# Attention block on one core: the value's low and high half side by side, one 129-column matmul in place of two

## The chip, the core and the metric

The kernel runs on one core of one Trainium2 chip. TensorE (PE) multiplies, VectorE (DVE), ScalarE (ACT) and GpSimd (POOL) do the elementwise work, and SyncE (SP) issues the DMAs. The metric is the time of one execution on the device in microseconds. Times of single instructions come from one profiled execution.

## What is computed

16 images of 512 channels and 32 x 32 positions go through a group norm, an attention of 8 heads with 64 channels each over 1024 positions, and a projection with a residual:

```python
def qkv_attention(qkv, num_heads):
    B, C3, T = qkv.shape
    split = C3 // (3 * num_heads)
    q, k, v = jnp.split(qkv, 3, axis=1)
    scale = 1.0 / math.sqrt(math.sqrt(split))
    q = (q * scale).reshape(B * num_heads, split, T)
    k = (k * scale).reshape(B * num_heads, split, T)
    v = v.reshape(B * num_heads, split, T)
    w = jnp.einsum('bct,bcs->bts', q, k)
    w = jax.nn.softmax(w.astype(jnp.float32), axis=-1).astype(w.dtype)
    out = jnp.einsum('bts,bcs->bct', w, v)
    return out.reshape(B, -1, T)
...
xn = group_norm(xf, gamma, beta)
qkv = jnp.einsum('oc,bct->bot', w_qkv, xn) + b_qkv[None, :, None]
h = qkv_attention(qkv, NUM_HEADS)
h = jnp.einsum('oc,bct->bot', w_proj, h) + b_proj[None, :, None]
return (xn + h).reshape(b, c, *spatial)
```

The inputs and outputs are float32. The kernel keeps that precision on TensorE by writing each operand as a sum of two float16 numbers, a high and a low half, and adding three products: high x high, high x low and low x high.

## The kernel before

**Tiling.** The program is written out by hand for each engine; the order of each engine's instructions is that of its own loops, and semaphores join the engines. The outer loop runs over the 16 images, the next one over the 4 pairs of heads of an image. One pair is a `phase` of 16 steps: 2 halves of the queries (512 each) x 2 heads x 4 groups of two key tiles (128 keys each). `r` counts a phase's 8 rounds of two steps.

**A step.** On PE `score` (L934) forms the scores of two key tiles against 512 queries in the two banks of `sc`, 4 matmuls of 512 columns. ScalarE turns them into exponentials in `p32` (`numerators`, L519) and makes their high half `ph` (`high_numerators`, L526). The low half `pl` = `p32` - `ph` is formed on VectorE (L680), in steps 1, 5, 9 and 13 on GpSimd (L386). Two steps later PE's `weigh` (L950) multiplies the numerators with the values. The numerators are the weights that are loaded, 128 x 128 at a time; the values are what streams. `vh` holds the high half of the values, 64 channels and a column of ones behind them (the sum of the numerators comes out as a 65th column), `vl` the low half in a tensor of its own. For each of two key tiles and four query tiles of 128, `weigh` issues a matmul of 65 columns (`ph` with `vh`, L962) and one of 64 columns (`ph` with `vl`, L964) into the same columns of `o_acc`; then it waits for `pl` and issues eight of 65 columns (`pl` with `vh`, L970). `o_acc` is one bank; a query tile owns 65 of its columns, and 260 are in use.

**Between the steps.** After each `weigh` PE does half of a projection tile in the one bank `proj` (`tile`, L900): the q and k of the pair after next (r < 4), and for r >= 4 the output projection of the image before (pairs 0 and 1) or the values of the next image (pairs 2 and 3). Where there is no next image or no image before, the tile falls away. ScalarE takes the high half out of the bank (`qk_high` L498, `v_high` L503), VectorE the low half (`qk_lower` L637, `v_lower` L643); then PE may start the next tile in the bank (`bank_free`, L882). In every second step stand four matmuls for the row maxima (L925), which VectorE reduces (L663); the maxima of a pair go by DMA into `q_main` (`stack_max`), and the first scores of that pair wait for them.

**The end of a half head.** After four steps ScalarE copies `o_acc` into `att32` (`read_half`, L528 to L533); the next `weigh` with a new head waits for it. `read_half` stands in ScalarE's order between the exponential and the high half of an odd step (rounds 2, 4, 6 and 0 of the next pair). After two heads VectorE inverts the sums (`invert`, L687), and GpSimd's `finish_half` (L427) waits for the inverse, scales the rows and splits them into `att_qh` and `att_ql` (L436, L438, L440). SP then transposes both by DMA (`turn_half`); in the same queue stand the loads of the next pair's operands and the maxima. For the very last half VectorE does this work (`finish_last`, L731).

## Time and profile before

| | us |
|---|---|
| median of 3 runs | 3364.99 |
| lowest and highest run | 3363.41, 3367.25 |
| the profiled execution, around it all | 3364.95 |
| its span, first to last instruction | 3362.8 |

The page of the profile gives the busy time of each engine and, in 40 slices, the granted clock of TensorE. PE stands for matmuls, PEld for weight loads that run beside them. The end of a matmul in the trace is modelled: a matmul of 65 columns has a length of 0.19 us there and the next starts 0.03 us later. So the distance from start to start is what is read. Other views are the groups of instructions by line, the instructions in order of time, the list of who waited for whom, and the chain of work that ended last.

### The profile page before, as it was taken

The page shows a single profiled execution, that of the slowest core. Times are in us where ns is not written, and L with a number is a line of the kernel's source. Part 1 is how long each engine was busy: PE and PEld are TensorE (multiplying, and loading weights), DVE is VectorE, ACT ScalarE, POOL GpSimd, SP SyncE. Part 2 cuts the span into 40 slices and gives each one's busy share as a digit, 9 for nine tenths or more (in the row PEclk, how much of TensorE's full clock was granted, in tenths as well). Part 3 has the DMA queues.
Part 4 walks back from the last instruction along what each step waited for, and adds up shares of the span by engine and source line. Part 5 has one row for each costly group of instructions (what it writes and reads, how often), then busy time and mean ns, then how long its engine had stood idle before and what let it go on. Part 6 is the DMA issues. An engine that isn't in the chain of part 4 may idle for free.

```text
span 3362.8 us, 86283 instructions
## 1 busy us (share of the span) xinstructions
PE 3314.4 (99%) x37040; PEld 1775.3 (53%) x37040; DVE 2627.5 (78%) x2290; ACT 2455.4 (73%) x2766; POOL 1506.7 (45%) x1009
## 2 busy tenths in 40 slices
PE   7999999999999999999999999999999999999998
PEld 2455555555555555555555555555555555555554
DVE  6878778787787877878787787877878778787775
ACT  3777777777777777777777777777777777777776
POOL 0533636345363544635435354353534536345452
PEclk9999999999999999999999999999999999999999
DMA  3123232241321323313223222223223232241221
GB/s 123 39 55 89 64 89 63 53 108 49 86 76 44 108 60 74 86 47 90 64 73 83 70 74 61 78 75 87 58 59 94 63 86 64 52 111 48 59 81 47
DMA packets 250366, 242.87 MB, mean 72 GB/s; under 512 B 159360, under 2 KB 159360, under 8 KB 249984
## 3 DMA queue, kind: packets, MB, share of 16 engines
q1 hardware_dynamic: 249984, 237.36, 27.7%
q8 instruction: 291, 4.77, 0.6%
q14 instruction: 91, 0.75, 0.1%
HBM read 69.22 MB, written 33.55 MB: 31 GB/s over the span
## 4 chain that ended last, share of the span: by engine, by line
PE 97%; DVE 1%; ACT 1%; issue 1%; POOL 0%; DMA 0%; SPq 0%; DVEq 0%; POOLq 0%; ACTq 0%
PE sc L946 13%; PE sc L947 13%; PE proj L853 13%; PE proj L855 13%; PE proj L854 13%; PE o_acc L962 9%; PE side L925 8%; PE o_acc L970 7%; PE o_acc L964 7%; ACT p L519 1%; PE sc L853 1%; PE sc L854 1%; PE sc L855 1%; DVE max_all L663 0%; PE side L931 0%
## 5 line engine op out<-in xcount | busy, mean ns | idle before, releaser
L519 ACT ACTIVATE p<-sc 128x1024 f32<-128x1024 f32 x1024 | 1048.0, 1023 | 806.6 <-PE sc L947 794.3
L386 POOL TENSOR_TENSOR pl<-p,ph 128x1024 f16<-128x1024 f32 x252 | 539.0, 2139 | 1561.9 <-ACT ph L526 1412.4
L663 DVE TENSOR_REDUCE max_all<-side 128x2 f32<-128x2048 f32 x512 | 1169.8, 2285 | 43.7 <-PE side L925 40.9
L526 ACT ACTIVATE ph<-p 128x1024 f16<-128x1024 f32 x1024 | 1082.4, 1057 | 24.5
L680 DVE TENSOR_TENSOR pl<-p,ph 128x1024 f16<-128x1024 f32 x772 | 1024.4, 1327 | 19.7 <-ACT ph L526 19.7
L946 PE MATMUL sc<-q_cross,k_cross 128*128 128x512 f16 x2048 | 777.4, 380 | 15.4 <-ACT p L519 13.8
L947 PE MATMUL sc<-q_main,k_main 65*128 65x512 f16 x2048 | 779.3, 381 | 0.0
L962 PEld LDWEIGHTS o_acc<-vh,ph 128*128 128x128 f16 x8192 | 542.9, 98 | 277.0 <-issue 211.6
L962 PE MATMUL o_acc<-vh,ph 128*128 128x65 f16 x8192 | 634.0, 194 | 0.5 <-ACT ph L526 0.5
L964 PE MATMUL o_acc<-vl,ph 128*128 128x64 f16 x8192 | 628.5, 193 | 0.0
L964 PEld LDWEIGHTS o_acc<-vl,ph 128*128 128x128 f16 x8192 | 531.1, 98 | 62.6
L637 DVE SCALAR_TENSOR_TENSOR nat_l<-proj,bq,nat_h 128x512 f16<-128x512 f32 x248 | 186.2, 751 | 373.9 <-ACT nat_h L498 373.9
L970 PE MATMUL o_acc<-vh,pl 128*128 128x65 f16 x8192 | 415.5, 193 | 0.8 <-DVE pl L680 0.6
L855 PE MATMUL proj<-xh,wq_l 128*128 128x512 f16 x992 | 375.9, 379 | 0.0
L854 PE MATMUL proj<-xl,wq_h 128*128 128x512 f16 x992 | 375.5, 379 | 0.0
L853 PE MATMUL proj<-xh,wq_h 128*128 128x512 f16 x992 | 375.3, 378 | 0.0
L946 PEld LDWEIGHTS sc<-q_cross,k_cross 128*128 128x128 f16 x2048 | 204.1, 100 | 253.4 <-ACT p L519 16.9
L947 PEld LDWEIGHTS sc<-q_main,k_main 65*128 65x128 f16 x2048 | 200.5, 98 | 231.0 <-issue 0.6
L970 PEld LDWEIGHTS o_acc<-vh,pl 128*128 128x128 f16 x8192 | 316.1, 98 | 1.2 <-DVE pl L680 1.2
L925 PE MATMUL side<-nat_h 64*128 64x512 f16 x2048 | 310.8, 382 | 0.8 <-DVE max_all L663 0.7
L436 POOL TENSOR_TENSOR att_qh<-att,inv_sum 128x512 f16<-128x512 f32 x127 | 235.9, 1858 | 161.2 <-DVE inv_sum L687 161.2
L643 DVE TENSOR_TENSOR vl<-proj,vh 128x512 f16<-128x512 f32 x121 | 83.7, 692 | 178.2 <-ACT vh L503 178.2
(130 smaller groups left out, 3358.6 us busy)
## 6 DMA issues: line engine op xcount, KB each, us to landing
x_sb<-x SPq DMA_DIRECT2D x64, 512.0 KB, 5.8
stage<-x SPq DMA_DIRECT2D x120, 256.0 KB, 5.1
y<-stage SPq DMA_DIRECT2D x120, 256.0 KB, 2.0
q_cross<-nat_h SPq DMA_DIRECT2D x128, 128.0 KB, 2.3
q_cross<-nat_l SPq DMA_DIRECT2D x128, 128.0 KB, 2.3
k_cross<-nat_l SPq DMA_DIRECT2D x128, 128.0 KB, 2.4
k_cross<-nat_h SPq DMA_DIRECT2D x128, 128.0 KB, 2.3
q_main<-nat_h SPq DMA_DIRECT2D x128, 128.0 KB, 2.4
```

Source lines behind the costliest of these rows:

```text
L519: nc.scalar.activation(p32[:, s % 2, :, :], sc[:, :, :], ACT.Exp, scale=1.0 / MS).then_inc(exp_done, 1)
L526: nc.scalar.activation(ph[:, s % RING, :, :], p32[:, s % 2, :, :], ACT.Copy).then_inc(ph_done, 1)
L663: nc.vector.tensor_reduce(max_all[:, :, n], side[:, :, :, :].rearrange("p h k t -> p h (k t)"), axis=AX.X, op=ALU.max).then_inc(max_reduce ...
L680: nc.vector.tensor_tensor(pl[:, s % RING, :, :], p32[:, s % 2, :, :], ph[:, s % RING, :, :], ALU.subtract).then_inc(pl_done, 1)
L853: mm(bank, wh, mh, start=c == 0, stop=False)
L854: mm(bank, wh, ml, start=False, stop=False)
L855: last = mm(bank, wl, mh, start=False, stop=c == CT - 1)
L946: mm(sc[:, k, :], k_cross[:, par, h, keys], q_cross[:, par, h, queries], start=True, stop=False)
L947: last = mm(sc[:, k, :], k_main[:, par, h, keys], q_main[:, par, h, queries], start=False, stop=True)
L962: mm(o_acc[:, n * OW:(n + 1) * OW], ph[:, s % RING, k, queries], vh[:, vpar, st + k, head, 0:OW], start=st + k == 0 and n == 0, stop=False ...
L964: mm(o_acc[:, n * OW:n * OW + D], ph[:, s % RING, k, queries], vl[:, vpar, st + k, head, :], start=False, stop=False, skip_group_check=True)
L970: last = mm(o_acc[:, n * OW:(n + 1) * OW], pl[:, s % RING, k, queries], vh[:, vpar, st + k, head, 0:OW], start=False, stop=st + k == KT - ...
```

## The change

The high and the low half of the values move into one tensor `v`. For each head a row holds 64 low columns, 64 high columns, and the ones (`VW` is 130). For query tiles 1, 2 and 3 one matmul of 129 columns multiplies `ph` with low, high and ones at once. Its output has the low products in 64 columns of their own, to the left of the tile's 65: tile `n` owns the columns from `129 n` for its sums, and its low products stand in the 64 columns before these. Tile 0 has no room to its left and keeps its two matmuls of 65 and 64 columns. The matmuls with `pl` stay as they are, in the new places. `o_acc` is now used over 452 columns (`ACC` = 3 x 129 + 65), and `read_half` copies 452 instead of 260. The low products are added afterwards in `att32`: a new tensor_tensor of 2 x 3 x 64 elements a partition, on GpSimd at the head of `finish_half` (127 times) and on VectorE in `finish_last` (once). GpSimd's addition waits for the copy (`half_read`), and the scaling behind it waits for the addition (`att_summed`) and for the inverse, as before.

```diff
-VW = D + 2
+VW = 2 * D + 2
 OW = D + 1
+WIDE = 2 * D + 1
...
-        vh = sb("vh", [P, 2, KT, HEADS, VW], f16)
-        vl = sb("vl", [P, 2, KT, HEADS, D], f16)
+        v = sb("v", [P, 2, KT, HEADS, VW], f16)
...
-        att32 = sb("att32", [P, 2, 2, QB, OW], f32)
+        att32 = sb("att32", [P, 2, 2, QB, WIDE], f32)
...
+        ACC = (QB - 1) * WIDE + OW
...
                 low = att_ql[:, u, :, :, :].rearrange("t n h d -> t h n d")
+                pool.wait_ge(half_read, 4 * g + 2 * u + 2)
+                tt(att32[:, u, :, 1:QB, 0:D], att32[:, u, :, 1:QB, 0:D], att32[:, u, :, 0:QB - 1, OW:WIDE],
+                   ALU.add).then_inc(att_summed, 1)
+                pool.wait_ge(att_summed, 2 * g + u + 1)
                 pool.wait_ge(inv_done, 2 * g + u + 1)
...
-                nc.scalar.activation(vh[:, vpar, st, :, 0:D], by_head(bank[:, :]), ACT.Copy).then_inc(v_hi, 1)
+                nc.scalar.activation(v[:, vpar, st, :, D:2 * D], by_head(bank[:, :]), ACT.Copy).then_inc(v_hi, 1)
...
-                nc.scalar.activation(att32[:, u, h, :, :].rearrange("t n w -> t (n w)"), o_acc[:, 0:QB * OW],
+                nc.scalar.activation(att32[:, u, h, :, :].rearrange("t n w -> t (n w)")[:, 0:ACC], o_acc[:, 0:ACC],
                                      ACT.Copy).then_inc(half_read, 1)
...
-                nc.vector.tensor_tensor(vl[:, vpar, st, :, :], by_head(bank[:, :]), vh[:, vpar, st, :, 0:D],
+                nc.vector.tensor_tensor(v[:, vpar, st, :, 0:D], by_head(bank[:, :]), v[:, vpar, st, :, D:2 * D],
                                         ALU.subtract).then_inc(v_low, 1)
...
                 for k in range(2):
-                    for n in range(QB):
+                    values = v[:, vpar, st + k, head, :]
+                    mm(o_acc[:, 0:OW], ph[:, s % RING, k, 0:P], values[:, D:WIDE],
+                       start=st + k == 0, stop=False, skip_group_check=True)
+                    mm(o_acc[:, 0:D], ph[:, s % RING, k, 0:P], values[:, 0:D],
+                       start=False, stop=False, skip_group_check=True)
+                    for n in range(1, QB):
                         queries = slice(n * P, (n + 1) * P)
-                        mm(o_acc[:, n * OW:(n + 1) * OW], ph[:, s % RING, k, queries], vh[:, vpar, st + k, head, 0:OW],
-                           start=st + k == 0 and n == 0, stop=False, skip_group_check=True)
-                        mm(o_acc[:, n * OW:n * OW + D], ph[:, s % RING, k, queries], vl[:, vpar, st + k, head, :],
+                        mm(o_acc[:, n * WIDE - D:n * WIDE + OW], ph[:, s % RING, k, queries], values[:, 0:WIDE],
                            start=False, stop=False, skip_group_check=True)
...
-                        last = mm(o_acc[:, n * OW:(n + 1) * OW], pl[:, s % RING, k, queries],
-                                  vh[:, vpar, st + k, head, 0:OW], start=False,
+                        last = mm(o_acc[:, n * WIDE:n * WIDE + OW], pl[:, s % RING, k, queries],
+                                  v[:, vpar, st + k, head, D:WIDE], start=False,
                                   stop=st + k == KT - 1 and n == QB - 1, skip_group_check=True)
```

On PE, at the end of one `weigh` and the start of a tile of the next values, this stood before. A row is a line of the code, the operation, what it writes and reads, the output's shape, and in brackets the semaphores it waits for. The pair of L962 and L964 stands eight times in a row, and the last one is shown:

```order
L962 MATMUL o_acc<-vh,ph 128x65
L964 MATMUL o_acc<-vl,ph 128x64
L970 MATMUL o_acc<-vh,pl 128x65 [waits pl_done]
L970 MATMUL o_acc<-vh,pl 128x65 x7
L853 MATMUL proj<-xh,wq_h 128x512 [waits v_low]
L854 MATMUL proj<-xl,wq_h 128x512
L855 MATMUL proj<-xh,wq_l 128x512
```

Now, for the second key tile of a step (the first key tile has the same first three rows ahead of these):

```order
L972 MATMUL o_acc<-v,ph 128x65
L974 MATMUL o_acc<-v,ph 128x64
L978 MATMUL o_acc<-v,ph 128x129 x3
L984 MATMUL o_acc<-v,pl 128x65 [waits pl_done]
L984 MATMUL o_acc<-v,pl 128x65 x7
```

A step has 6 matmuls fewer, 10 instead of 16 ahead of the wait for `pl`; what it waits for and what stands behind it is unchanged. In the whole program 6144 of 37040 matmuls go.

On GpSimd, between two low halves of the numerators, `finish_half` of a first half (u = 0) stood so before:

```order
L386 TENSOR_TENSOR pl<-p,ph 128x1024 [waits pv_done,ph_done] x2
L436 TENSOR_TENSOR att_qh<-att,inv_sum 128x2x4x64 [waits att_turned0,inv_done]
L438 TENSOR_TENSOR att<-att,inv_sum 128x8x64 [waits att_hi]
L440 TENSOR_TENSOR att_ql<-att,att_qh 128x2x4x64 [waits att_scaled]
L386 TENSOR_TENSOR pl<-p,ph 128x1024 [waits pv_done,ph_done] x2
```

and now it stands so:

```order
L390 TENSOR_TENSOR pl<-p,ph 128x1024 [waits pv_done,ph_done] x2
L438 TENSOR_TENSOR att<-att 128x2x3x64 [waits half_read]
L444 TENSOR_TENSOR att_qh<-att,inv_sum 128x2x4x64 [waits att_turned0,inv_done,att_summed]
L446 TENSOR_TENSOR att<-att,inv_sum 128x8x64 [waits att_hi]
L448 TENSOR_TENSOR att_ql<-att,att_qh 128x2x4x64 [waits att_scaled]
L390 TENSOR_TENSOR pl<-p,ph 128x1024 [waits pv_done,ph_done] x2
```

The addition stands ahead of the three old operations, with a wait for the copy, and everything behind it in GpSimd's queue stays in its order.

## Rows read from the trace of the kernel before

**Rows 1.** The page: busy time of each engine; TensorE's granted clock in 40 slices
```profile
PE 3314.4 (99%) x37040; PEld 1775.3 (53%) x37040; DVE 2627.5 (78%) x2290; ACT 2455.4 (73%) x2766; POOL 1506.7 (45%) x1009
...
PEclk9999999999999999999999999999999999999999
```

**Rows 2.** The page: the chain that ended last, share by engine
```profile
PE 97%; DVE 1%; ACT 1%; issue 1%; POOL 0%; DMA 0%; SPq 0%; DVEq 0%; POOLq 0%; ACTq 0%
```

**Rows 3.** PE in time order: start us, length us, engine, line, operation
```profile
1503.71 0.19 PE L962 MATMUL o_acc<-vh,ph 128*128 128x65 f16 x1
...
1504.18 0.41 PE L970 MATMUL o_acc<-vh,pl 128*128 128x65 f16 x8
...
1507.33 0.20 PE L962 MATMUL o_acc<-vh,ph 128*128 128x65 f16 x1
...
1507.83 0.40 PE L970 MATMUL o_acc<-vh,pl 128*128 128x65 f16 x8
1508.07 0.38 PE L853 MATMUL proj<-wq_h,xh 128*128 128x512 f16 x1
...
1509.36 0.38 PE L946 MATMUL sc<-q_cross,k_cross 128*128 128x512 f16 x1
...
1510.23 0.19 PE L962 MATMUL o_acc<-vh,ph 128*128 128x65 f16 x1
...
1510.71 0.40 PE L970 MATMUL o_acc<-vh,pl 128*128 128x65 f16 x8
```

**Rows 4.** Groups by line: busy us, mean ns of one, idle before
```profile
L962 PEld LDWEIGHTS o_acc<-vh,ph 128*128 128x128 f16 x8192 | 542.9, 98 | 277.0 <-issue 211.6 <-ACT ph L526 2.7
...
L438 POOL TENSOR_TENSOR att<-att,inv_sum 128x512 f32<-128x512 f32 x127 | 136.6, 1076 | 10.0
...
L532 ACT ACTIVATE att<-o_acc 128x260 f32<-128x260 f32 x256 | 97.8, 382 | 1.8 <-PE o_acc L970 1.8
...
L503 ACT ACTIVATE vh<-proj 128x512 f16<-128x512 f32 x121 | 72.2, 597 | 2.5 <-PE proj L855 2.5
```

**Rows 5.** Time order, eighth image, pair 0: ACT, DVE, then PE
```profile
1529.70 1.02 ACT L519 ACTIVATE p<-sc 128x1024 f32<-128x1024 f32 x1 [1.43 <-PE sc L947]
1530.62 0.38 ACT L532 ACTIVATE att<-o_acc 128x260 f32<-128x260 f32 x1
...
1531.84 0.69 ACT L498 ACTIVATE nat_h<-proj,bq 128x512 f16<-128x512 f32 x1
...
1532.56 0.75 DVE L637 SCALAR_TENSOR_TENSOR nat_l<-proj,bq,nat_h 128x512 f16<-128x512 f32 x1 [1.07 <-ACT nat_h L498]
...
1531.53 0.38 PE L946 MATMUL sc<-q_cross,k_cross 128*128 128x512 f16 x1
...
1533.77 0.38 PE L853 MATMUL proj<-xh,wq_h 128*128 128x512 f16 x1
```

**Rows 6.** PE's waits (us, times, longest); ACT in the last pair
```profile
PE sc L946 <- ACT p L519: 13.8, 31, 1.2
...
3330.70 1.02 ACT L519 ACTIVATE p<-sc 128x1024 f32<-128x1024 f32 x1
...
3331.89 1.06 ACT L526 ACTIVATE ph<-p 128x1024 f16<-128x1024 f32 x1
...
3332.86 1.02 ACT L519 ACTIVATE p<-sc 128x1024 f32<-128x1024 f32 x1
```

**Rows 7.** The chain in time order, last image, pair 2 to 3
```profile
3293.28 1.90 POOL att L438
...
3301.56 0.38 PE sc L946
```

**Rows 8.** GpSimd's wait for the inverse; POOL, PE in pair 1
```profile
POOL att_qh L436 <- DVE inv_sum L687: 161.2, 97, 12.2
...
1584.03 2.13 POOL L386 TENSOR_TENSOR pl<-p,ph 128x1024 f16<-128x1024 f32 x1
...
1588.17 0.40 PE L970 MATMUL o_acc<-vh,pl 128*128 128x65 f16 x8
```

More of the change, by code:

```diff
@@ L194, in attention_block_kernel @@
         att_turned = [sem(f"att_turned{u}") for u in range(2)]
+        att_summed = sem("att_summed")
         att_scaled = sem("att_scaled")
@@ L604, in _ @@
         def _(dve):
-            nc.vector.memset(vh[:, :, :, :, D:VW], 1.0).then_inc(rows_ready, 1)
+            nc.vector.memset(v[:, :, :, :, 2 * D:VW], 1.0).then_inc(rows_ready, 1)
             def gn_stats(nb, n):
@@ L737, in finish_last @@
                 dve.wait_ge(att_lo, 2 * LAST + 1)
+                tt(att32[:, 1, :, 1:QB, 0:D], att32[:, 1, :, 1:QB, 0:D], att32[:, 1, :, 0:QB - 1, OW:WIDE],
+                   ALU.add).then_inc(att_summed, 1)
+                dve.wait_ge(att_summed, 2 * LAST + 2)
                 dve.wait_ge(att_turned[1], TURNED * LAST)
```

## The prediction

> **What bounds the kernel now.** I read the page first. TensorE is busy in 3314.4 us, 99% of the span, ScalarE in 73%, GpSimd in 45%, and the granted clock is full in every slice [rows 1]; the chain that ended last lies on PE for 97% of the span [rows 2]. A busy share alone proves little, since the ends of matmuls are modelled, so the second view is PE in order of time: start follows start without a gap [rows 3]. The third is the list of waits: PE waited for ScalarE's exponentials 31 times, 13.8 us together [rows 6], the longest entry of PE in that list. So the time is the sum of PE's start-to-start distances, and a change counts if it shortens one, or if another engine becomes late.
>
> Not all of the program is like that. The projection tiles are missing in pairs 0 and 1 of the first image from r=4 on (16 steps) and in pairs 2 and 3 of the last image (32 steps). There an exponential, the next scores and the next exponential follow each other, 2.16 us a step (3330.70 to 3332.86), and the 24 matmuls of the weighting lie beside the exponential [rows 6]. What PE saves in these 48 steps I count at nothing. 976 of 1024 steps are left.
>
> **The merged matmuls.** For each of the two key tiles of a step, three pairs of 65 and 64 columns become three matmuls of 129. The columns stay the same (8 times 64.5 = 516; 65 + 64 + 3 x 129 = 516), and so do the 8 matmuls with pl. What goes is 6 matmuls a step, with 6 weight loads. What one is worth depends on the part of the distance that doesn't grow with the columns.
> - Narrow: three blocks of 16 matmuls (65 and 64 in turn) take 0.47, 0.50 and 0.48 us from the first start to that of the first matmul with pl [rows 3], 30.2 ns each. Over all 1024 such blocks it is 30.4 ns; I take 30.3, 60.6 a pair. At 2.4 GHz, the level of the granted clock here [rows 1], 64.5 columns are 26.9 ns, so 3.4 ns lie on top.
> - Wide: the ten 512-column matmuls from 1508.07 to 1510.23 take 216.0 ns each [rows 3]; the columns are 213.3, so 2.7 lie on top. The first six alone are 215.0, with 1.7 on top.
> - No 129-column matmul is in the trace. 129 columns are 53.75 ns. With 2.7 on top it is 56.4; bounds are 57.2 (the narrow ones' 3.4 on top) and 55.4 (1.7). I take 56.4, because the blocks differ by up to 2 ns a matmul (29.4 to 31.3), which looks like an occasional hitch when a weight load of 98 ns [rows 4] has to be started every 30 ns; at 56 ns there is more room. A pair saves 4.2 ns, bounds 3.4 and 5.2.
>
> 976 x 6 = 5856 pairs x 4.2 ns = **24.6 us**; bounds 19.9 and 30.5.
>
> The Trainium skill, page "TensorE: Matmul & The Clock Gate", section "Wait — 56ns, not 53.3ns?", puts the fixed part at about 2.5 ns whatever the width. By that estimate a pair would save only 2.5 ns, 14.6 us in all. The narrow blocks measure more than it allows (30.3 ns, not 29.4), so the trace agrees for the wide ones and not for the narrow ones.
>
> **ScalarE's copy of the accumulator** (L532) grows from 260 to 452 columns. 260 take 382 ns and 512 (L503, also a plain copy out of PSUM) take 597 [rows 4]: 0.853 ns a column, so 546 ns, 164 more, 256 times, 42 us of ScalarE's time. Behind it in ScalarE's queue stand the high copy of the numerators and the high half of the next projection tile. Who waits for that? The tightest place is the one `proj` bank: around step 5 of a pair 0 (eighth image). The copy of the accumulator starts at 1530.62, the tile's high half at 1531.84, VectorE's low half at 1532.56 to 1533.31, and PE takes the bank again at 1533.77: 0.46 us to spare [rows 5]. 0.16 of it goes to the copy and 0.03 to PE, which comes sooner; 0.27 stays. The scores wait for the exponential before the copy, with 0.81 us to spare (1530.72 to 1531.53) [rows 5]. So nothing is lost in the 976 steps. In the 48 others ScalarE stands level with the chain: in the step of 3330.70 its last copy ends about when the next exponential may begin [rows 6]. 12 copies lie there; 0 to 2.0 us, I take 1.0.
>
> **GpSimd's new addition**, 127 times, and once on VectorE. It is 384 elements a partition; L438 does 512 in 1076 ns on average [rows 4], so 0.8 us, and L438 took 1.90 in the last image, where a VectorE operation on SBUF ran beside it [rows 7], so up to 0.8 more. It waits for the copy rather than the inverse, and GpSimd stood 161.2 us, 97 times, waiting for that inverse [rows 8], 1.66 us a time: most additions fit in there. Where no idle stands ahead of them, in pair 1 with the normalisation, the next thing in the queue is the low half of step 5, 1584.03 to 1586.16, which PE wants at 1588.17 [rows 8]: 2.0 us to spare against at most 1.6. Behind the addition also come the transposes on SP's queue. Only once does somebody wait for these: before pair 3 of the last image, the finishing (att at 3293.28), the transposes, the maxima's DMA behind them, then the scores at 3301.56 [rows 7]. The addition can begin while the inverse is still awaited; 0 to 1.6 us, I take 0.6. The last addition, on VectorE (0.4 to 0.6 us), is under the four output tiles of the first half, which PE works off meanwhile. The layout of v (130 elements from head to head) costs nothing that I see: 65 columns at a step of 66 and 64 columns at a step of 64 already run in the same blocks at one pace [rows 3].
>
> **Sum.** 24.6 - 1.0 - 0.6 = 23.0 us less. The profiled execution took 3364.95 us around its span of 3362.8; the median of the three runs is 3364.99, so no correction. Forecast: **3342.0 us**. About 0.2%, 6.7 us, is what a measurement can tell from no change.
>
> **Rivals.**
> A, only the wide ones' fixed part goes. The hitches of the narrow ones don't hang on their number and stay in the stream; a pair then saves 2.7 ns. For it: the hitch is unexplained. Against it: ten 512-column matmuls in a row show none of it. 2.7 ns x 5856 = 15.8, less 1.6 to 3.7: 3351 to 3353. Chance 0.13.
>
> B, the additions disturb VectorE. They run against the low halves (L680) on SBUF, both get longer, and VectorE comes late to the `proj` bank. For it: L438 at 1.90 instead of 1.08. Against it: VectorE stood 1.07 us idle before L637 in the tight place [rows 5]. It would have to lose 1.07 and the 0.27 left, and 0.18 more at each of 127 additions to cancel 23 us: about 3360 to 3370. Chance 0.08.
>
> C, slower: the weight loads come to light behind 129-column matmuls. A load takes 98 ns [rows 4], and it is hidden behind narrow and 512-column matmuls alike; if a 129-column one could not run beside the next load, its distance would be 98 instead of the pair's 60.6. 5856 x 37.4 = 219 us, 3583. It turns to a loss from 60.6 ns a matmul. Against it speaks every block in [rows 3]. Chance 0.04. The same page, section "Back-to-back issue gap", gives about 81 ns a matmul for streams of loads and 128-column matmuls; by that estimate 5856 x 20.4 = 119 us would be lost, 3484. It says about 131 for 512 columns, and the trace has 216, so I don't lean on it.
>
> D, slower: ScalarE's longer copy costs far more than its columns. Only above 0.43 us extra would the `proj` bank be late; some 180 tiles follow such a copy, so from about 0.6 us extra (a copy of 1.0 us) the kernel gets slower; at 0.8 extra it is 3342 + 180 x 0.37 = 3409. Against it: 1024 columns take L519 1.02 us [rows 5]. Chance 0.02.
>
> **Chances and range.** Forecast (3335.5 to 3347) 0.70, A 0.13, B 0.08, C 0.04, D 0.02; 0.03 is for more gain than the bounds. The range takes the forecast's bounds (30.5 with nothing lost gives 3334.5; I stop at 3335.5) and goes up to 3353, the end of A, and leaves 0.17 out. Faster 0.86, the same 0.08 (B), slower 0.06 (C, D).
>
> **What would show it.** The three 129-column matmuls start 56 to 57 ns apart; the 16-matmul blocks of 0.48 us become 10 matmuls in 0.46, and a step is 25 ns shorter (a phase of 51.5 us about 51.1). The copy stands at 546 ns, the addition at 0.8 us, mostly in GpSimd's former wait for the inverse. PE's waits grow by less than 3 us. It is wrong if the 129s are over 58 ns apart, or if `proj` matmuls start to wait for VectorE in the list of waits.

## The result and the profile after

The changed kernel takes **3346.23 us** (median of 6 runs, 3344.54 to 3346.81) against 3364.94 (6 runs, 3363.36 to 3367.25) of the kernel before on the same chip: ratio 0.9945, 95% interval 0.9935 to 0.9955. It is 18.7 us faster; 23.0 were forecast, and the time lies in the range. The profiled executions have spans of 3342.9 and 3362.8 us, 19.9 apart.

From the page of the changed kernel, the rows that answer to [rows 1] and [rows 2]:

```profile
PE 3291.6 (98%) x30896; PEld 1753.6 (52%) x30896; DVE 2635.3 (79%) x2291; ACT 2478.6 (74%) x2766; POOL 1657.8 (50%) x1136
...
PEclk9999999999999999999999999999999999999999
...
PE 96%; DVE 1%; ACT 1%; issue 1%; POOL 0%; DMA 0%; SPq 0%; ACTq 0%; DVEq 0%; POOLq 0%
```

6144 matmuls and as many weight loads are gone. TensorE still is the chain, ScalarE has 23 us more to do, GpSimd 151 and VectorE 8. The groups by line (busy us, mean ns of one, idle before) answer to [rows 4]:

```profile
L978 PEld LDWEIGHTS o_acc<-v,ph 128*128 128x128 f16 x6144 | 377.9, 97 | 0.0
...
L540 ACT ACTIVATE att<-o_acc 128x452 f32<-128x452 f32 x256 | 138.8, 542 | 1.8 <-PE o_acc L984 1.8
...
L438 POOL TENSOR_TENSOR att<-att 128x384 f32<-128x384 f32 x127 | 141.8, 1116 | 16.8 <-ACT att L540 16.8
```

The copy takes 542 ns (546 forecast), the addition 1116 in the mean (800 forecast); most of the 127 additions take 1000, fifteen take longer, up to 1992. PE in order of time (start us, length us, engine, line, operation), one step, answers to [rows 3]:

```profile
1506.68 0.19 PE L972 MATMUL o_acc<-v,ph 128*128 128x65 f16 x1
1506.71 0.19 PE L974 MATMUL o_acc<-v,ph 128*128 128x64 f16 x1
1506.74 0.33 PE L978 MATMUL o_acc<-v,ph 128*128 128x129 f16 x3
1506.90 0.19 PE L972 MATMUL o_acc<-v,ph 128*128 128x65 f16 x1
1506.93 0.19 PE L974 MATMUL o_acc<-v,ph 128*128 128x64 f16 x1
1506.97 0.33 PE L978 MATMUL o_acc<-v,ph 128*128 128x129 f16 x3
1507.13 0.41 PE L984 MATMUL o_acc<-v,pl 128*128 128x65 f16 x8
1507.38 0.38 PE L864 MATMUL proj<-xh,wq_h 128*128 128x512 f16 x1
```

The ten matmuls ahead of the low ones take 0.45 us (1506.68 to 1507.13). Over the steady part of the trace one 129-column matmul starts 55.9 ns after the other (56.0 if the third of each three is counted too, behind which a narrow one comes). The waits of PE (us in total, times, longest) answer to [rows 6]:

```profile
PE sc L957 <- ACT p L527: 15.5, 31, 1.2
...
PE o_acc L984 <- DVE pl L688: 0.8, 2, 0.6
```

**Where the time went.** I read the start of the first score matmul of a step in both traces. Between step 64 (the second image begins) and step 960 (pair 0 of the last image) lie 896 steps with all their work; I call them the steady steps. Before:

```profile
275.17 0.38 PE L946 MATMUL sc<-q_cross,k_cross 128*128 128x512 f16 x1
...
3161.69 0.38 PE L946 MATMUL sc<-q_cross,k_cross 128*128 128x512 f16 x1
```

After:

```profile
273.25 0.38 PE L957 MATMUL sc<-q_cross,k_cross 128*128 128x512 f16 x1
...
3141.01 0.38 PE L957 MATMUL sc<-q_cross,k_cross 128*128 128x512 f16 x1
```

| stretch | before, us | after, us | difference |
|---|---|---|---|
| up to the first score | 76.54 | 76.06 | -0.5 |
| first image (64 steps) | 198.63 | 197.19 | -1.4 |
| steady (896 steps) | 2886.52 | 2867.76 | -18.8 |
| last image, pairs 0 and 1 | 102.94 | 102.28 | -0.7 |
| last image, pairs 2 and 3, up to the first score of the last step | 69.31 | 70.75 | +1.4 |
| from there to the end | 28.9 | 28.9 | 0.0 |

So a steady step is 20.9 ns shorter. A block is what one `weigh` issues, 24 or 18 matmuls, from its first start to that of the matmul behind it. It stands either behind a score or behind the four matmuls for the row maxima (a maxima pass). Mean over the steady steps, half of them of either kind, the start-to-start distances in the block say where the difference lies:

| in a steady block, ns | before | after | difference |
|---|---|---|---|
| the six merged pairs | 358.9 | 335.8 | -23.1 (3.85 a pair) |
| the two pairs that stay 65 and 64 columns | 126.3 | 129.0 | **+2.7** |
| the eight low ones | 243.6 | 242.5 | -1.1 |
| outside the block | 2492.8 | 2493.3 | +0.5 |

Behind a maxima pass alone the six pairs give 24.3 and the two that stay lose 4.0; behind a score it is 21.7 and 1.4. The forecast had put the pairs that stay, and the new place of v, at nothing; the loss needed an explanation.

### The profile page after: what moved, and what is told of

It is laid out like the page before. It is cut to its first block, busy times and chain, and to the rows that moved or that the text cites. A ratio compares the mean times of both kernels' runs of the same rounds, so it can differ in the third digit from the quotient of the medians.

```text
span 3342.9 us, 74125 instructions
## 1 busy us (share of the span) xinstructions
PE 3291.6 (98%) x30896; PEld 1753.6 (52%) x30896; DVE 2635.3 (79%) x2291; ACT 2478.6 (74%) x2766; POOL 1657.8 (50%) x1136
## 4 chain that ended last, share of the span: by engine, by line
PE 96%; DVE 1%; ACT 1%; issue 1%; POOL 0%; DMA 0%; SPq 0%; ACTq 0%; DVEq 0%; POOLq 0%
PE sc L957 13%; PE sc L958 13%; PE proj L864 13%; PE proj L866 13%; PE proj L865 13%; PE o_acc L978 10%; PE side L936 8%; PE o_acc L984 7%; PE o_acc L972 3%; PE o_acc L974 2%; ACT p L527 1%; PE sc L864 1%; PE sc L866 1%; PE sc L865 1%; DVE max_all L671 0%
## 5 line engine op out<-in xcount | busy, mean ns | idle before, releaser
L688 DVE TENSOR_TENSOR pl<-p,ph 128x1024 f16<-128x1024 f32 x772 | 1035.1, 1341 | 19.2 <-ACT ph L534 19.2
L957 PE MATMUL sc<-q_cross,k_cross 128*128 128x512 f16 x2048 | 777.1, 379 | 17.2 <-ACT p L527 15.5
L978 PE MATMUL o_acc<-v,ph 128*128 128x129 f16 x6144 | 574.9, 219 | 0.0
L984 PE MATMUL o_acc<-v,pl 128*128 128x65 f16 x8192 | 414.6, 193 | 1.1 <-DVE pl L688 0.8
L972 PE MATMUL o_acc<-v,ph 128*128 128x65 f16 x2048 | 400.7, 196 | 0.5 <-ACT ph L534 0.5
L974 PE MATMUL o_acc<-v,ph 128*128 128x64 f16 x2048 | 395.9, 193 | 0.0
L978 PEld LDWEIGHTS o_acc<-v,ph 128*128 128x128 f16 x6144 | 377.9, 97 | 0.0
L972 PEld LDWEIGHTS o_acc<-v,ph 128*128 128x128 f16 x2048 | 198.9, 97 | 276.6 <-issue 211.2
L984 PEld LDWEIGHTS o_acc<-v,pl 128*128 128x128 f16 x8192 | 342.5, 97 | 1.8 <-DVE pl L688 1.8
L957 PEld LDWEIGHTS sc<-q_cross,k_cross 128*128 128x128 f16 x2048 | 204.1, 100 | 255.0 <-ACT p L527 18.7
L444 POOL TENSOR_TENSOR att_qh<-att,inv_sum 128x512 f16<-128x512 f32 x127 | 212.0, 1670 | 54.5 <-POOL att L438 49.1
```

Of the source, the lines that this page charges most:

```text
L688: nc.vector.tensor_tensor(pl[:, s % RING, :, :], p32[:, s % 2, :, :], ph[:, s % RING, :, :], ALU.subtract).then_inc(pl_done, 1)
L957: mm(sc[:, k, :], k_cross[:, par, h, keys], q_cross[:, par, h, queries], start=True, stop=False)
L972: mm(o_acc[:, 0:OW], ph[:, s % RING, k, 0:P], values[:, D:WIDE], start=st + k == 0, stop=False, skip_group_check=True)
L978: mm(o_acc[:, n * WIDE - D:n * WIDE + OW], ph[:, s % RING, k, queries], values[:, 0:WIDE], start=False, stop=False, skip_group_check=True)
L984: last = mm(o_acc[:, n * WIDE:n * WIDE + OW], pl[:, s % RING, k, queries], v[:, vpar, st + k, head, D:WIDE], start=False, stop=st + k == K ...
```

## Experiments

**A unit.** The trace stamps starts in whole ns. But the mean of one place of the block, over the steady steps of one head behind a score, or behind a maxima pass, lies for most places within 0.1 ns of a whole multiple of 0.83 ns, which is the period of 1.2 GHz (the granted clock is full in these stretches, which is 2.4). I call it a tick. Of matmuls that wait for nothing, 64 columns take 34 ticks (28.3 ns), 65 take 35 (29.2), 129 take 67 (55.8): half the columns, rounded up, plus 2. Beyond that, every few matmuls, one starts 1 to 8 ticks late, and the first distance of a block is 4 ticks longer behind a score and some 12 behind a maxima pass. These are the "hitches" of the forecast; below I call them extras. Where a place is said to have a number of ticks, it is such a mean.

**Theory and rivals.** The forecast's theory was that extras belong to narrow matmuls, which come too fast for their weight loads, and that a 129-column one has room. Against it: the extras come with the number of matmuls, whatever their width; or they come of something in the new layout. The first four runs change the order, undo the merging alone, and take the addition away.

### The order of the matmuls

```diff
+                    def wide(n):
+                        mm(o_acc[:, n * WIDE - D:n * WIDE + OW], ph[:, s % RING, k, n * P:(n + 1) * P],
+                           values[:, 0:WIDE], start=False, stop=False, skip_group_check=True)
                     mm(o_acc[:, 0:OW], ph[:, s % RING, k, 0:P], values[:, D:WIDE],
                        start=st + k == 0, stop=False, skip_group_check=True)
+                    wide(1)
                     mm(o_acc[:, 0:D], ph[:, s % RING, k, 0:P], values[:, 0:D],
                        start=False, stop=False, skip_group_check=True)
-                    for n in range(1, QB):
...
+                    wide(2)
+                    wide(3)
```

> Same as the changed kernel, only the order inside a weigh block differs: per key tile 65, 129, 64, 129, 129 columns instead of 65, 64, 129, 129, 129. Theory 1 (the changed kernel's trace shows an extra 4 ns nearly always at the second narrow matmul of a run, 33 ns instead of 29, and none at a single one after a wide one): lone narrow matmuls cost 29 ns, a step gets 3.5 ns (after scores) to 9.4 ns (after a maxima pass) shorter, 6.5 on average x 976 = 6.3 us; 3346.2 - 6.3 = 3339.9. Theory 2 (a fixed price for every switch from wide to narrow): five switches a step instead of three, 8 ns more, 3354. Theory 3 (the 64 columns pay because they add onto the columns written just before): the pair is apart, so as theory 1, 3340.

Measured: 3346.73 us (ratio 0.9946, 0.9934 to 0.9958). Its steady steps:

```profile
274.98 0.38 PE L957 MATMUL sc<-q_cross,k_cross 128*128 128x512 f16 x1
...
3142.74 0.38 PE L957 MATMUL sc<-q_cross,k_cross 128*128 128x512 f16 x1
```

2867.76 us, the same as the changed kernel to 0.01. The narrow matmuls had 129-column ones between them, and the extras didn't go: the extra that had stood on the 64-column matmul now stood on the 129-column one beside it, with the same 7 ticks where the head is 0 or 4. Neither the gain nor the loss that was thought possible came.

In the second one all six 129-column matmuls stand first, and then the four narrow ones and the eight low ones in a row:

```diff
                 for k in range(2):
                     values = v[:, vpar, st + k, head, :]
-                    mm(o_acc[:, 0:OW], ph[:, s % RING, k, 0:P], values[:, D:WIDE],
-                       start=st + k == 0, stop=False, skip_group_check=True)
-                    mm(o_acc[:, 0:D], ph[:, s % RING, k, 0:P], values[:, 0:D],
-                       start=False, stop=False, skip_group_check=True)
                     for n in range(1, QB):
...
+                for k in range(2):
+                    values = v[:, vpar, st + k, head, :]
+                    mm(o_acc[:, 0:OW], ph[:, s % RING, k, 0:P], values[:, D:WIDE],
+                       start=False, stop=False, skip_group_check=True)
+                    mm(o_acc[:, 0:D], ph[:, s % RING, k, 0:P], values[:, 0:D],
+                       start=False, stop=False, skip_group_check=True)
```

> Same as the changed kernel, only the order differs: the six 129-column matmuls of a step first, then the four of 65 and 64, then the eight of 65 with pl: one run of twelve narrow ones. Theory 1 (hitch at the second of a run, then about every fourth): wide part 335 ns + entry, twelve narrow ones about 365, together 702 to 710 against 702 to 713 now: 3346, within 2 us. Theory 2 (a price for every switch from wide to narrow): one switch instead of three, 8 ns less a step, 3338.4.

Measured: 3345.94 us (0.9944, 0.9931 to 0.9956), steady 2867.10 us. Twelve narrow ones in a row cost no more than four and eight. What follows of both: in these three orders the sum of the extras is the same to 0.7 us in 2867, and the order only says which matmul shows them.

### The merging undone

```diff
                         queries = slice(n * P, (n + 1) * P)
-                        mm(o_acc[:, n * WIDE - D:n * WIDE + OW], ph[:, s % RING, k, queries], values[:, 0:WIDE],
+                        mm(o_acc[:, n * WIDE:n * WIDE + OW], ph[:, s % RING, k, queries], values[:, D:WIDE],
+                           start=False, stop=False, skip_group_check=True)
+                        mm(o_acc[:, n * WIDE - D:n * WIDE], ph[:, s % RING, k, queries], values[:, 0:D],
                            start=False, stop=False, skip_group_check=True)
```

> One part of the change undone: the matmuls are 65 and 64 columns again (eight pairs a step), but they write into the new places, and the tensor v, the copy of 452 columns and the addition on GpSimd and VectorE stay. My sum says that these cost nothing in the 976 full steps and 1 to 3 us at the two ends: 3366 to 3368 against 3364.9 before. The rival (layout, copy or addition slow PE or its helpers in the steady part) has it at 3370 or more; if the layout alone brought something it would be under 3364.

Measured: 3371.93 us, ratio 1.0022 (1.0013 to 1.0031): slower than the kernel before. Its steady steps:

```profile
274.60 0.38 PE L957 MATMUL sc<-q_cross,k_cross 128*128 128x512 f16 x1
...
3166.81 0.38 PE L957 MATMUL sc<-q_cross,k_cross 128*128 128x512 f16 x1
```

2892.21 us, 5.7 more than the kernel before, though the matmuls are the same in number, width and order. In the new layout, places and copy, the merging is worth 2892.21 - 2867.76 = 24.45 us there (4.5 ns a pair), and the rest of the change takes 5.7 of it back. The blocks say where: 741.0 ns after a maxima pass and 729.1 after a score, for 734.6 and 723.0. The loss is in PE's distances and not in a wait.

### The addition

The addition on GpSimd and VectorE and its waits are left out (the low parts of query tiles 1 to 3 are missing in the output).

```diff
-                pool.wait_ge(half_read, 4 * g + 2 * u + 2)
-                tt(att32[:, u, :, 1:QB, 0:D], att32[:, u, :, 1:QB, 0:D], att32[:, u, :, 0:QB - 1, OW:WIDE],
-                   ALU.add).then_inc(att_summed, 1)
-                pool.wait_ge(att_summed, 2 * g + u + 1)
...
```

> The changed kernel without the addition of the low products (on GpSimd and on VectorE) and its two waits; this part of the result is left out. If the addition is hidden but for the place before pair 3 of the last image: 0.5 to 1.5 us less than 3346.2, the steady phases as long as now. Rival (the additions disturb VectorE or delay the low halves): more than 3 us less.

Measured: 3343.22 us (0.9938, 0.9925 to 0.995). That is 3.0 us under the changed kernel, on the line between the two expectations, so the traces have to decide. The steady steps take 2867.75 us: there the addition costs nothing. Pair 2 of the last image is the one place where it shows: 37.82 us with it, 36.94 without, 0.88 less. The changed kernel's chain in time order (start us, us, what) shows it in the path to the last pair's scores, where [rows 7] had only the three old operations:

```profile
3269.79 0.97 POOL att L438
...
3270.83 1.92 POOL att_qh L444
...
3281.12 0.38 PE sc L957
```

The other differences to the changed kernel (0.9 up to the first score, 0.5 in the first image) lie where the program doesn't differ but for one addition a pair, and kernels of this set that are alike there scatter by as much.

### Where the 5.7 us come from

Sorted by head, the changed kernel's blocks after a score take 705.4, 698.3, 700.2 and 702.7 ns for heads 0 to 3, and heads 4 to 7 repeat these four numbers. A row of v has 130 values, 260 bytes, so the heads begin 0, 4, 8 and 12 bytes behind a multiple of 16. (That they begin at a multiple of 16 follows from the order in which the tensors are declared: the rows of all those ahead of v are whole multiples of 16 bytes.) The next runs set this place on purpose. First rows 272 bytes apart, so that all heads begin at 0:

```diff
-VW = 2 * D + 2
+VW = 2 * D + 8
...
```

(In this kernel and the next ones, small tensors of the normalisation move into unused columns of `att32`, to make room.)

> The changed kernel with the rows of v 272 bytes apart in place of 260, so that every head's row starts at a multiple of 16 bytes (at 260 the heads start at 0, 4, 8 and 12 bytes past one, heads 4 to 7 like 0 to 3). The room comes from the last query tile's unused columns of att32, where the small tensors of the normalisation now lie. In the changed kernel's trace the 18 matmuls of a step take 705.4, 698.3, 700.2 and 702.7 ns for heads 0 to 3 behind a score (717.4, 710.4, 710.0 and 713.8 behind a maxima pass), and the same for heads 4 to 7 to within 0.6. Theory 1, the place of the row within 16 bytes sets what the narrow matmuls lose: all heads read 705.3 and 717.4, the second 65-column one of each row and every third low one stands 7 ticks of 1.2 GHz late everywhere, steady 896 steps 2867.8 + 896 x 4.0 ns = 2871.4 us, time 3349.8 us. Theory 2, it is something else that goes with the head (its place in the step order, PE's queue, PSUM): the four values stay as they are, steady 2867.8, time 3346.3.

Then the same, with every row 4 bytes further on:

```diff
+LEAD = 2
...
-                    values = v[:, vpar, st + k, head, :]
+                    values = v[:, vpar, st + k, head, LEAD:VW]
...
```

> As the kernel with rows 272 bytes apart, but each row begins 4 bytes further on, so that every head stands as heads 1 and 5 stand in the changed kernel (698.3 and 710.4 ns). Theory 1, the place within 16 bytes decides: all heads read 698.4 and 710.6, steady 2867.8 - 896 x 3.0 ns = 2865.1 us, 6.3 us less than with rows from 0, time 3343.5 us, the fastest of the kernels that compute all. Theory 2, something else that goes with the head: no difference from the rows from 0, heads apart as in the changed kernel, 3346.3 us.

Measured: 3350.95 us (0.9961, 0.9948 to 0.9973) from byte 0 and 3345.70 (0.9944, 0.9932 to 0.9957) from byte 4. The steady steps, first from byte 0:

```profile
276.24 0.38 PE L961 MATMUL sc<-q_cross,k_cross 128*128 128x512 f16 x1
...
3147.54 0.38 PE L961 MATMUL sc<-q_cross,k_cross 128*128 128x512 f16 x1
```

and from byte 4:

```profile
276.33 0.38 PE L961 MATMUL sc<-q_cross,k_cross 128*128 128x512 f16 x1
...
3142.68 0.38 PE L961 MATMUL sc<-q_cross,k_cross 128*128 128x512 f16 x1
```

2871.30 and 2866.35 us, where 2871.4 and 2865.1 were expected; the blocks of all eight heads are 705.0 to 706.2 and 717.1 to 717.7 ns in the one, 698.3 to 699.2 and 710.4 to 710.9 in the other. Two kernels that differ in 4 bytes of a start are 4.9 us apart. The place of the row within 16 bytes changes the extras; this is shown, not argued.

That the unmerged kernel's loss is this too was tested with the kernel before and v's new layout alone (old places in `o_acc`, short copy, no addition):

```diff
-VW = D + 2
+VW = 2 * D + 2
...
-        vh = sb("vh", [P, 2, KT, HEADS, VW], f16)
-        vl = sb("vl", [P, 2, KT, HEADS, D], f16)
+        v = sb("v", [P, 2, KT, HEADS, VW], f16)
...
```

> The kernel before with v's new layout alone: 24 matmuls of 65 and 64 columns, the old places in o_acc, the short copy, no addition. The unmerged kernel, which has the new places, the longer copy and the addition as well, lost 5.7 us in its steady 896 steps (2892.2 against 2886.5 us) and 7.2 in all. Theory 1, the layout in SBUF costs it (the low half's row starts 4, 8 or 12 bytes past a multiple of 16 for heads 1 to 3, where it was always on one): steady 2892.2, blocks of 741.0 and 729.1 ns, time 3370.2 us. Theory 2, the places in PSUM or the copy cost it (values that start at odd and at even columns): steady 2886.5, blocks 734.6 and 723.0, time 3364.7 us. Between: each its share.

Measured: 3369.75 us, ratio 1.0018 (1.0009 to 1.0027), steady 2892.21, to 0.01 the figure of the unmerged one. Of the steady steps' 5.7 us the layout in SBUF costs all; the places in PSUM, the longer copy and the addition cost none there.

```profile
274.06 0.38 PE L945 MATMUL sc<-q_cross,k_cross 128*128 128x512 f16 x1
...
3166.26 0.38 PE L945 MATMUL sc<-q_cross,k_cross 128*128 128x512 f16 x1
```

And the kernel before, unmerged, with its own best place for all heads:

```diff
-VW = D + 2
+LEAD = 4
+VW = D + 8
...
```

> The kernel before, unmerged, with the best placing that its own heads show: the high half's rows 144 bytes apart in place of 132 and beginning 8 bytes behind a multiple of 16, as heads 2 and 6 stand there now (729.0 ns a step behind a maxima pass and 718.7 behind a score, where all heads' mean is 734.6 and 723.0); the low half's rows stay 128 bytes apart. Theory 1, the place of the rows decides for the unmerged matmuls too: every head reads 729.0 and 718.7, steady 896 steps 2886.5 - 896 x 5.0 ns = 2882.0 us, time 3364.4 - 5 = 3359.4 us, and the merged kernel at its best placing (steady 2866.4 us) is then 15.7 us ahead of the unmerged one at its best, not 24.5 as it is in v's new layout. Theory 2, the place bears on the 129-column form and the layout with both halves alone: steady 2886.5, time 3364.4.

Measured: 3360.20 us, ratio 0.9985 (0.9976 to 0.9994).

```profile
275.79 0.38 PE L947 MATMUL sc<-q_cross,k_cross 128*128 128x512 f16 x1
...
3157.82 0.38 PE L947 MATMUL sc<-q_cross,k_cross 128*128 128x512 f16 x1
```

The steady steps take 2882.03 us; 2882.0 was expected. So with the best place that I know for either, the merging is worth 2882.03 - 2866.35 = 15.7 us in the steady steps, 2.9 ns a pair.

### What the extras hang on

A further column of ones (66 and 130 columns), from byte 4:

```diff
-OW = D + 1
-WIDE = 2 * D + 1
+OW = D + 2
+WIDE = 2 * D + 2
...
```

> The kernel with rows 272 bytes apart from byte 4 on (every head 698.5 ns behind a score and 710.7 behind a maxima pass, steady 896 steps 2866.4 us), with a second column of ones: the 65-column matmuls have 66, the 129-column ones 130, all even, and no value stands alone at the end of a row. A matmul's start-to-start distance was 35 ticks of 1.2 GHz for 65 columns, 34 for 64 and 67 for 129, which is half the columns rounded up plus two; 66 and 130 columns give the same 35 and 67. What is left are some 13 ticks of extras in a step (4 each on three narrow ones, 1 on one or two). Theory 1, the extras come of the odd value at the row's end: they go, 12 x 0.83 ns = 10 ns a step, steady 2857.4 us, time 3336.7 us. Theory 2, only where the row starts within 16 bytes counts, or where it ends in them (2 bytes further on now, from the 6th to the 8th byte behind the multiple): no difference or some 2 ns a step, steady 2864.5 to 2868, time 3344 to 3347 us. Theory 3, an extra tick for every further column: 18 x 0.42 = 7.5 ns a step, steady 2873.1, time 3352.5 us.

Measured: 3345.00 us (0.9941, 0.9928 to 0.9953), steady 2866.36, and the same blocks to 0.4 ns: no difference. An odd number of columns isn't the cause. A start at an odd value, byte 6, in the kernel with 65 and 129 columns:

```diff
-LEAD = 2
+LEAD = 3
```

> The rows 272 bytes apart, but from byte 6 on, an odd number of 2-byte values behind a multiple of 16 bytes (from byte 0: 705.3 ns a step behind a score; from byte 4: 698.6; the changed kernel's heads at 8 and 12 bytes: 700.3 and 702.8). Theory 1, the place within 16 bytes alone sets the extras and 6 bytes lies between 4 and 8: 699.4 ns, steady 2867.1 us, time 3346.4 us. Theory 2, values are read in pairs of 4 bytes, and a 64-column row that starts between two pairs touches 33 of them in place of 32: one tick of 1.2 GHz more for the two 64-column matmuls of a step, none for 65 and 129 columns, 701.1 ns, steady 2868.6, time 3347.9 us. Theory 3, a start off 4 bytes costs every matmul much (half the rate): over 1000 ns a step, time over 3650 us.

Measured: 3356.10 us (0.9976, 0.9967 to 0.9986).

```profile
273.91 0.38 PE L961 MATMUL sc<-q_cross,k_cross 128*128 128x512 f16 x1
...
3150.44 0.38 PE L961 MATMUL sc<-q_cross,k_cross 128*128 128x512 f16 x1
```

The steady steps take 2876.53 us, 706.7 to 708.5 ns a block after a score: worse than any of the starts at 0, 4, 8 and 12 bytes, 10.2 us behind byte 4. None of the three theories has that. Theory 2's tick stands on both 64-column matmuls, but three or four of the 129-column ones have 1 or 2 as well, which it doesn't explain. The order of the places is thus 4, 8, 12, 0, 6 bytes (698.7, 700.3, 702.8, 705.3, 707.5 ns; 8 and 12 are heads 2, 6 and 3, 7 of the changed kernel, the others have a run of their own). The Trainium skill, page "SBUF — State Buffer", section "Specifications (TRN2)", says that SBUF is read in lines of 16 bytes, with a penalty at each cross to a new line. That the place within 16 bytes counts agrees with it. But a 64-column row from byte 0 touches the fewest lines (128 bytes, eight), and byte 0 is among the slow places, so the number of lines touched doesn't explain the sizes.

Last, width. Six of the eight low matmuls get 81 columns for 65 (16 columns of the low half are multiplied as well, and the output changes by them):

```diff
-                        last = mm(o_acc[:, n * WIDE:n * WIDE + OW], pl[:, s % RING, k, queries],
-                                  v[:, vpar, st + k, head, D:WIDE], start=False,
+                        more = 16 if n else 0
+                        last = mm(o_acc[:, n * WIDE - more:n * WIDE + OW], pl[:, s % RING, k, queries],
+                                  v[:, vpar, st + k, head, D - more:WIDE], start=False,
```

> The changed kernel with 81 in place of 65 columns in the six low matmuls of query tiles 1 to 3 (16 columns of the values' low half are multiplied as well, and land where they would belong), per step. By half the columns plus two such a matmul takes 43 ticks of 1.2 GHz for 35, so the low block's eight take 273.3 ns without extras; now they have 233.3 without and 242.5 with them. Theory 1, the extras come once every four or five matmuls whatever their width, as the same sum in all three orders of the merged matmuls suggests: 273.3 + 9.2 = 282.5 ns, + 40.0 ns a step, + 35.8 us over the steady 896 steps, time 3346.3 + 40.5 = 3387 us. Theory 2, the extras belong to narrow matmuls, and 43 ticks hide them: 273.3 to 275, + 31.5 ns a step, steady + 28.2 us, time 3378 us. The forecast rested on theory 2's reading (fewer narrow ones, more room for the rest).

Measured: 3385.62 us (one run), steady steps:

```profile
276.95 0.38 PE L957 MATMUL sc<-q_cross,k_cross 128*128 128x512 f16 x1
...
3180.54 0.38 PE L957 MATMUL sc<-q_cross,k_cross 128*128 128x512 f16 x1
```

2903.59 us, 35.8 more than the changed kernel: theory 1's figure. The extras stand at the same matmuls with the same 4 to 7 ticks, though these now are 43 ticks long. For a head at byte 0 they come at every fifth matmul of a block, be it of 64, 65, 81 or 129 columns (512-column ones were not tried among them). So the forecast's theory of the narrow ones is wrong. Every matmul here has a weight load of its own, and no run parts the two: "by the number of matmuls" may as well be by the number of loads.

### The cover of the copy

The copy is made twice in a row, so that it ends 0.54 us later:

```diff
-                                     ACT.Copy).then_inc(half_read, 1)
+                                     ACT.Copy).then_inc(first_copy, 1)
+                act.wait_ge(first_copy, 4 * g + 2 * u + h + 1)
+                nc.scalar.activation(att32[:, u, h, :, :].rearrange("t n w -> t (n w)")[:, 0:ACC], o_acc[:, 0:ACC],
+                                     ACT.Copy).then_inc(half_read, 1)
```

> ScalarE copies o_acc to att32 twice in a row, so that the copy that frees o_acc and the projection bank's next reader behind it end 0.54 us later, 256 times. The forecast had 0.27 us left for the projection tiles beside the longer copy. Theory 1, that reading of the cover is right: behind three of four copies the projection tile is late by 0.54 + 0.10 - 0.27 = 0.37 us or less, x 192 = up to 71 us, and less where the tile is one of v, which begins later: 3390 to 3417 us. Theory 2, the cover is much larger than that (the scores' own, 0.8 us, and the weigh's, 1.84 us): nothing but the tile-less steps, 12 x 0.5 = 6 us, 3352 us. Theory 3, there is none at all: 256 x 0.64 = 164 us, 3510 us.

Measured: 3410.06 us (one run), 64 more, as theory 1 has it. The waits of PE in it:

```profile
PE proj L868 <- DVE nat_l L649: 27.9, 123, 0.2
PE sc L961 <- ACT p L528: 18.8, 33, 1.2
```

The projection tile now waits for VectorE 123 times. In the changed kernel the place of [rows 5] reads (ACT, DVE, then PE):

```profile
1520.56 0.54 ACT L540 ACTIVATE att<-o_acc 128x452 f32<-128x452 f32 x1
...
1521.94 0.69 ACT L506 ACTIVATE nat_h<-proj,bq 128x512 f16<-128x512 f32 x1
...
1522.66 0.75 DVE L645 SCALAR_TENSOR_TENSOR nat_l<-proj,bq,nat_h 128x512 f16<-128x512 f32 x1 [0.96 <-ACT nat_h L506]
...
1523.66 0.38 PE L864 MATMUL proj<-xh,wq_h 128*128 128x512 f16 x1
```

1523.41 to 1523.66: 0.25 us are left, where the forecast had 0.27. The second copy ends 0.57 us after the first, so 0.32 should come to light at such a place. Step by step against the changed kernel, the loss stands in two steps of each pair, 0.40 us each, and in pairs 2 and 3 in two more, 0.25 and 0.14; in no other of a pair's 16 steps is there any. In the mean over the steady pairs it is 1.0 us for four copies, which is the 0.25 us a copy of the whole kernel (64 / 256). At the tightest places 0.57 - 0.40 = 0.17 us of cover could be used, then, and not the 0.25 that stand between the end of one operation and the start of the next; where the 0.08 go isn't shown.

## Why the prediction came out as it did

**The bound was right.** The gain came as the sum of PE's start-to-start distances, TensorE is 96% of the chain after as well, and no wait took the gain: PE's wait for the exponentials grew from 13.8 to 15.5 us.

**The size of a pair: near, in part by luck.** A 129-column matmul takes 56.0 ns for 56.4, inside the bounds. The pairs that went had taken 59.8 ns and not 60.6: the 60.6 are a mean over all 16 matmuls, and the first pair, which stays, carries the longer start of the block (66.1 ns). So a merged pair saved 3.85 ns for 4.2. The luck is that this worth isn't a fixed one: it is 4.5 ns in v's layout and 2.9 with each kernel at its best place, and the forecast's reason doesn't tell the two apart.

**The reason given for it: wrong.** The forecast explained the narrow ones' excess by weight loads that must start every 30 ns, and read the wide ones as having room. The runs with the order changed and with 81 columns show that extras come by the number of matmuls and not by their width. That is what rival A had said, that they don't hang on the number of narrow ones; but A let them stay in the stream, and they went: the merging takes 6 of 24 matmuls away, and their share of the extras with them. With each kernel at its best place a block is 19.0 ns shorter (723.7 to 704.7), which is 23 ticks: 12 of columns and fixed part (six times 69 ticks for 67), and 11 of extras, where a quarter of the 36 in the unmerged block would be 9. 1.5 ns of the 19.0 are lost again outside the block, which no run explains.

**The layout of v: the failed step.** "Costs nothing that I see" was read from 65 and 64 columns running "in the same blocks at one pace", which says nothing on where a row begins. In the steady steps it costs 5.7 us unmerged (2892.21 for 2886.52). The merging gives 24.45 in that layout, and 24.45 - 5.7 = 18.8 us is what the steady steps got; the forecast's 4.2 ns a pair would have made them 22.6 us shorter. By places in the block the 3.8 us between the two are the pair's 0.35 ns (1.9), the 2.7 ns on the two pairs that stay (2.4) and the 0.5 ns outside the block (0.4), less the 1.1 ns that the low ones gained (1.0). How much of each is the layout can't be told, since the order of the matmuls decides which of them shows an extra. Nor would the best place known have brought the rest: with rows from byte 4 the steady steps are 20.2 us shorter than before, 2.4 short of the 22.6.

**The copy: right.** 542 ns for 546, 0.25 us of cover left for 0.27, and the doubled copy shows that this cover is real and how soon it ends. Pair 3 of the last image, where the chain from step to step has ScalarE in it, got 0.54 us longer (32.39 to 32.93). It stayed so without the addition, it is 32.92 in the unmerged kernel and 32.39 with the layout alone, and the doubled copy adds another 2.3 to it (35.25): this is the copy's term, 1.0 forecast.

**The addition: right in its places, mis-sized.** 1.00 us in most places and 1.12 in the mean, for 0.8. In the last image it cost 0.88 us for 0.6: it took 0.97 there, with 0.07 until the next operation, nearly all of it in the chain. Elsewhere it is hidden, as told, in the former wait for the inverse. The row of [rows 8] with 161.2 us is gone, and in its place stand

```profile
POOL att_qh L444 <- POOL att L438: 49.1, 91, 0.6
POOL att L438 <- ACT att L540: 16.8, 2, 10.1
```

The first of them names the wrong releaser. In the 93 places where GpSimd stands idle for over 0.2 us behind the addition, `att_qh` starts 0.13 us after the end of VectorE's inverse, every time: it is still the inverse that it waits for, and the addition of 1.00 us lies whole in the 1.66 us that GpSimd had waited. The low half in pair 1 keeps 0.54 us of its 2.0 to spare (it ends at 1577.16, PE wants it at 1577.70):

```profile
1575.04 2.12 POOL L390 TENSOR_TENSOR pl<-p,ph 128x1024 f16<-128x1024 f32 x1
...
1577.70 0.41 PE L984 MATMUL o_acc<-v,pl 128*128 128x65 f16 x8
```

Both terms of the end together: 1.4 us measured, 1.6 forecast.

**The rivals.** B (VectorE disturbed): PE's waits for its low halves are 0.8 us, and no such row stands for `nat_l`. C (weight loads come to light behind 129 columns): 55.9 ns a matmul. The Trainium skill's figure that the forecast named for it (page "TensorE: Matmul & The Clock Gate", section "Back-to-back issue gap", about 81 ns for a load and 128 columns) isn't met here. D (a copy of far more than its columns): 542 ns.

**The first image** gave 1.4 us that no term of the sum has; only some 1.0 of it is the steps' own (48 x 20.9 ns). The rest goes with TensorE's clock in one stretch: the granted clock was 0.76 there before and 1.00 after. (On the forecast's page a 9 stood for this slice too, since a 9 is 90% or more; "full in every slice" was not exact.) Before (stretch, its length, busy time of the engines, the granted clock, DMA share, GB/s):

```profile
168.00:171.00 3.00, 3.00 (x38) 1.53 (x38) 1.76 (x1) 2.08 (x2) 3.00 (x2) 0.76 0.20 47
```

After:

```profile
168.00:171.00 3.00, 2.50 (x43) 1.90 (x42) 2.87 (x2) 2.50 (x4) 3.00 (x2) 1.00 0.22 51
```

This comes and goes among kernels that don't differ there (the first image takes 197.1 to 199.9 us in the merged ones that compute all), so times that are 2 us apart say little here, and the steady steps were compared instead. By them the rows from byte 4 beat the changed kernel by 1.4 us; by the times (3345.70 and 3345.00 against 3346.23) the difference can't be told.

**Left open:** what an extra is, whether it hangs on the matmul or on its weight load, why it comes at every fourth or fifth matmul, and why byte 4 is the best place and byte 0 a bad one.

## What to carry to other kernels

In a stream of short matmuls each has a fixed part, here 2 ticks and about 1 tick more of extras, so merging two that share their weights paid 2.9 ns a pair at the best places and 4.5 in one layout, and the gain is counted by matmuls removed, not by their width. A mean over a whole block also holds what stays in it, so the price is better taken from the matmuls that go. A change of layout is a term of its own: sort the distances of the old trace by where the streamed rows begin within 16 bytes before putting it at nothing, and place the rows by the best one (here, with 129 columns, 4 bytes behind a multiple of 16, with a row step that is one itself). A cover is worth what its smallest place leaves, and somewhat less than the gap that the time order shows (0.17 of 0.25 us); doubling the covered operation is a cheap way to see it.

## What of the hardware was not expected

- The start-to-start distance of matmuls comes in steps of 0.83 ns at the full granted clock: 34, 35, 43 and 67 ticks for 64, 65, 81 and 129 columns, extras apart; 66 and 130 columns cost no more than 65 and 129.
- The extras depend on the byte at which the streamed row begins: 698.7 ns for the 18 matmuls of a block from byte 4, 705.3 from byte 0, 707.5 from byte 6, an odd value. Two other orders of the matmuls, with the rows where they were, gave the same sum to 0.7 us in 2867.
- Unmerged, with 65- and 64-column rows that both begin at 4, 8 or 12 bytes, the extras are some 4 to 5 ticks at every second matmul; with the low row at 0 and the high one at 8 they are 5 ticks in four matmuls (2882.03 against 2892.21 us in the steady steps).
- GpSimd's addition of 384 columns took 1000 ns in most places (1116 in the mean), where its multiplication of 512 had taken 1042 (1076); the column count alone didn't size it.
